# One block for the token stage and the experts, with the first choice ranked by quarters of the tokens

### What does this kernel compute?

```python
# layer 0: one expert of 8 per token, and a shared expert
normed = _layernorm(x, ln_w, ln_b); xf = normed.reshape(-1, h)
logits = xf @ router_w
top_idx = jnp.argmax(logits, axis=-1)
top_score = jax.nn.sigmoid(jnp.max(logits, axis=-1))
for e in range(8):
    xe = xf * jnp.where(top_idx == e, top_score, 0.0)[:, None]
    routed += (silu(xe @ gate_w[e]) * (xe @ up_w[e])) @ down_w[e]
shared = silu(xf @ sh_gate) * (xf @ sh_up) @ sh_down
x = _layernorm(x + x + routed + shared)
# layer 1: no norm ahead of the router, the two best experts, gates = sigmoid(top_k values)
```

### Which lines change?

The two blocks become one, with no barrier between them. The logits lie in two banks that take turns, a quarter of the tokens (8 columns) in each, and are read there: the copy to an own tile is gone, and in layer 1 a masked copy, without the first choice, is written when a quarter is marked. For each quarter VectorE marks the first choice, keeps a running count along the columns, and TensorE adds the rank within the column and the counts of the columns before, by two small matmuls into a bank of its own. When all quarters are marked, the rows of each expert are known, and each quarter's positions are the rank plus the expert's base; GpSimd waits for each quarter by itself. The hidden tile of part 0 now comes behind the placement of all quarters, and the experts' numbers of the tiles behind that. Layer 1's second choice is placed as before, but for the mask. In the diff, helpers that only move (the token stage's own) and the declarations are left out; `first_placed` of quarter 0 comes ahead of the ranks of quarter 3.

```diff
+WHOLE = 2.0 ** 23
...
+    RUN = sb("RUN", [P, PIECES, NE, PN + 1])
+    INC = sb("INC", [P, PIECES, NE, PN + 1])
...
+    def logit(n, z=1):
+        at = 512 * (BANKS + n // PN % 2) + NE * (n % PN)
+        return ps[:, at:at + NE * z]
+
+    def ranks(q):
+        at = 512 * (6 + q % 2)
+        return ps[:, at:at + NE * PN].rearrange("p (e n) -> p e n", e=NE)
+
+    def ends():
+        return ps[:, 512 * BANKS + 256:512 * BANKS + 256 + NE]
+
+    def marked(q):
+        return RUN[:, q, :, 1:PN + 1]
...
-                pool.wait_ge(s_pos, c + 1)
                 for n in range(NT):
+                    if c == 0 and n % PN == 0:
+                        pool.wait_ge(s_pos, n // PN + 1)
+                    elif c and n == 0:
+                        pool.wait_ge(s_pos, PIECES + 1)
...
+            def mask(q):
+                nc.vector.scalar_tensor_tensor(k.LOG[:, :, columns_of(q)], marked(q), -BIG,
+                                               logit(PN * q, PN).rearrange("p (n e) -> p e n", e=NE),
+                                               ALU.mult, ALU.add).then_inc(s_free, 1)
+
+            def marks(q):
+                by_n = k.c("eight").unsqueeze(1).broadcast_to((P, PN, NE))
+                if q == 0:
+                    rlink(nc.vector.memset(RUN[:, 0, :, 0], 0.0))
+                else:
+                    rlink(nc.vector.tensor_copy(RUN[:, q, :, 0], INC[:, q - 1, :, PN]))
+                dve.wait_ge(t_lg, q + 1)
+                lg = logit(PN * q, PN).rearrange("p (n e) -> p n e", e=NE)
+                top = MX[0][:, columns_of(q)]
+                rlink(nc.vector.tensor_reduce(top, lg, AX_X, ALU.max))
+                rlink(nc.vector.tensor_tensor(BEST[:], lg, spread(top, NE), ALU.is_equal))
+                rlink(nc.vector.tensor_tensor(BEST[:], BEST[:], by_n, ALU.mult))
+                rlink(nc.vector.tensor_reduce(FIRST[:], BEST[:], AX_X, ALU.max))
+                rlink(nc.vector.tensor_tensor(marked(q).rearrange("p e n -> p n e"), by_n, spread(FIRST[:], NE), ALU.is_equal))
+                if choices > 1 and q < PIECES - 1:
+                    mask(q)
+                nc.vector.tensor_tensor_scan(INC[:, q].rearrange("p e n -> p (e n)"), k.c("run"),
+                                             RUN[:, q].rearrange("p e n -> p (e n)"), 0.0, ALU.mult, ALU.add
+                                             ).then_inc(s_run, 1)
+                if choices > 1 and q == PIECES - 1:
+                    mask(q)
+                dve.wait_ge(s_run, q + 1)
+
+            def rank_taken(q):
+                dve.wait_ge(s_rank, q + 1)
+                rlink(nc.vector.tensor_tensor(OWN[:], marked(q), ranks(q), ALU.mult))
+                nc.vector.tensor_reduce(RANK[:, columns_of(q)], OWN[:].rearrange("p e n -> p n e"), AX_X, ALU.add
+                                        ).then_inc(s_rk, 1)
+                dve.wait_ge(s_rk, q + 1)
+
+            def bases():
+                dve.wait_ge(s_ends, 1)
+                rlink(nc.vector.tensor_scalar(ROWS[:], ends(), 1.0 / P, 0.5 - 0.5 / P, ALU.mult, ALU.add))
+                rlink(nc.vector.tensor_scalar(ROWS[:], ROWS[:], WHOLE, None, ALU.add))
+                rlink(nc.vector.tensor_scalar(ROWS[:], ROWS[:], WHOLE, float(P), ALU.subtract, ALU.mult))
+                rlink(nc.vector.tensor_tensor_scan(BASE0[:], k.c("ones2")[:, 0:NE], ROWS[:], 0.0, ALU.mult, ALU.add))
+                rlink(nc.vector.tensor_tensor(BASE0[:], BASE0[:], ROWS[:], ALU.subtract))
+
+            def first_placed(q):
+                rlink(nc.vector.tensor_tensor(OWN[:], marked(q), BASE0[:].unsqueeze(2).broadcast_to((P, NE, PN)), ALU.mult))
+                rlink(nc.vector.tensor_reduce(AT0[:], OWN[:].rearrange("p e n -> p n e"), AX_X, ALU.add))
+                nc.vector.tensor_tensor(k.POS[:, 0, columns_of(q)], RANK[:, columns_of(q)], AT0[:], ALU.add).then_inc(s_pos, 1)
+                dve.wait_ge(s_pos, q + 1)
+
...
+            def second_best():
+                dve.wait_ge(s_free, PIECES)
+                rlink(nc.vector.tensor_reduce(MX[1][:], k.LOG[:].rearrange("p e n -> p n e"), AX_X, ALU.max))
+                nc.vector.tensor_tensor(EQ[:], k.LOG[:], MX[1][:].unsqueeze(1).broadcast_to((P, NE, NT)), ALU.is_equal
+                                        ).then_inc(s_mx, 1)
+                dve.wait_ge(s_mx, 1)
...
-            best(0)
-            gate(0)
+            if norm:
+                rlink(nc.vector.tensor_tensor(VAR[:], k.RSTD[:], k.RSTD[:], ALU.mult))
+                nc.vector.tensor_scalar(VAR[:], VAR[:], -EPS, 1.0 + EPS, ALU.mult, ALU.add).then_inc(t_var, 1)
+                for u in range(UNITS):
+                    tokens_normed(u)
+                dve.wait_ge(t_xf, UNITS)
+            ids(0)
+            marks(0)
+            marks(1)
+            rank_taken(0)
+            marks(2)
+            rank_taken(1)
+            gated(0, 0, slice(0, NT // 2))
             scaled(0, 0)
+            marks(3)
+            rank_taken(2)
+            bases()
+            first_placed(0)
+            rank_taken(3)
+            for q in range(1, PIECES):
+                first_placed(q)
+            gated(0, 1, slice(NT // 2, NT))
             hidden(0)
-            place(0)
             tile_experts(0)
...
+                if u == 2:
+                    pe.wait_ge(s_pos, 1)
+                    if choices > 1:
+                        pe.wait_ge(s_free, PIECES)
...
+            def logits(u):
+                pe.wait_ge(t_kept, u + 1)
+                q = u // 2
+                if u % 2 == 0 and q >= 2:
+                    pe.wait_ge(*((s_free, q - 1) if choices > 1 else (s_run, q - 1)))
...
+            def ranked(q):
+                pe.wait_ge(s_run, q + 1)
+                if q >= 2:
+                    pe.wait_ge(s_rk, q - 1)
+                nc.tensor.matmul(ranks(q), k.c("ahead"), marked(q), start=True, stop=False)
+                nc.tensor.matmul(ranks(q), k.c("ones"), INC[:, q, :, 0:PN], start=False, stop=True).then_inc(s_rank, 1)
+
+            def expert_rows():
+                pe.wait_ge(s_run, PIECES)
+                nc.tensor.matmul(ends(), k.c("ones"), INC[:, PIECES - 1, :, PN], start=True, stop=True).then_inc(s_ends, 1)
+
+            for u in range(UNITS):
+                turned_tokens(u)
+                if u:
+                    logits(u - 1)
+                if u >= UNITS - 2:
+                    ranked(u - UNITS + 2)
+            logits(UNITS - 1)
+            ranked(2)
+            expert_rows()
+            ranked(3)
             for u in range(PARTS):
...
-                if u == 0:
-                    count(0)
...
-                staged(nc, f"ffn_tokens{layer}", lambda sb, sem: ffn_tokens(nc, sb, ps, sem, k, layer), sems)
```

More of the change, by code:

```diff
@@ L42 @@
 CONST, CONST_W = columns([("ident", P), ("tri", P), ("ones", P), ("later", P), ("earlier", TT * T),
-                          ("ones2", NE * NT), ("ahead", P), ("eight", NE), ("m128", NT), ("tile", TILES), ("octal", TILES), ("slot", POOL), ("sel", TURNS * MH),
+                          ("ones2", NE * NT), ("ahead", P), ("eight", NE), ("m128", NT), ("tile", TILES), ("octal", TILES), ("slot", POOL), ("sel", TURNS * MH), ("run", NE * 9),
                           ("tid", NT + TILES)])
@@ L898, in ahead @@
         engine.sem_inc(s, by)
[L901 to L983, removed]
@@ L995 @@
 SECOND_BEST, SECOND_COUNT, SECOND_PLACE = 6, 6, 8
+BANKS, PIECES, PN = 4, 4, NT // 4
 def experts(nc, sb, ps, sem, dram, k, layer, choices):
@@ L1016, in experts @@
     HS = sb("HS", [P, STAGES, 2, T])
-    OH = [sb(f"OH{c}", [P, NE, NT]) for c in range(choices)]
+    OH1 = sb("OH1", [P, NE, NT])
     EQ = sb("EQ", [P, NE, NT])
+    VAR = sb("VAR", [P, NT])
+    XW = sb("XW", [P, SLOTS, 4, D])
+    BEST = sb("BEST", [P, PN, NE])
+    FIRST = sb("FIRST", [P, PN])
+    RUN = sb("RUN", [P, PIECES, NE, PN + 1])
+    INC = sb("INC", [P, PIECES, NE, PN + 1])
+    OWN = sb("OWN", [P, NE, PN])
+    RANK = sb("RANK", [P, NT])
+    AT0 = sb("AT0", [P, PN])
+    ROWS, BASE0 = sb("ROWS_E", [P, NE]), sb("BASE0", [P, NE])
+    norm = layer == 0
+    router = k.cf("router0" if norm else "router1")
     MX = [sb(f"MXR{c}", [P, NT]) for c in range(choices)]
@@ L1037, in experts @@
         "best_logit", "gate_tanh", "experts_marked", "counted", "placed", "tile_experts"))
+    t_var, t_rstd, t_xw, t_xf, t_tr, t_kept, t_lg = (sem(f"token_{n}") for n in (
+        "variance", "rstd", "weighted", "normed", "turned", "kept", "logits"))
+    s_run, s_free, s_rank, s_rk, s_ends = (sem(n) for n in (
+        "first_choice_marked", "logits_masked", "ranked", "rank_taken", "expert_rows"))
     s_rlink = sem("route_links")
@@ L1061, in stage, with counts, unit, tbank @@
         return ps[:, 1024 * (u % STAGES) + a:1024 * (u % STAGES) + z]
-    def counts(c, a=0, z=512):
-        return ps[:, 3072 + 512 * c + a:3072 + 512 * c + z]
+    def counts(a=0, z=512):
+        return ps[:, 3584 + a:3584 + z]
+    def unit(t, u):
```

(108 more changed lines are left out.)

### Where does the old version spend its time?

The page is one execution under the profiler, slowest core; times in us unless marked ns, Lnnn a source line. Parts: engine busy times, 40 slices in busy tenths (PEclk is TensorE's granted clock), DMA queues, the critical chain, the costliest instruction groups (busy, mean ns, idle before and its releaser), DMA issues. The chain is left out here.

```text
span 1062.4 us, 25235 instructions
## 1 busy us (share of the span) xinstructions
PE 878.1 (83%) x8753; PEld 718.8 (68%) x8753; DVE 714.3 (67%) x1936; ACT 507.1 (48%) x1055; POOL 480.2 (45%) x668
## 2 busy tenths in 40 slices
PE   6699999999986988991668888888886987999940
PEld 5578788888864878991445555555554877999940
DVE  6478889888974664565587777777751356566546
ACT  3344554445531212662636666666664211666524
POOL 4020122112221156564574666676521077777763
PEclk9999999999985589996778999999998688999975
DMA  8420000000000012323672233223100012333515
GB/s 304 175 126 1 0 0 0 0 0 0 0 0 1 13 35 60 91 77 94 161 128 45 48 58 58 50 52 63 34 4 1 0 49 73 96 99 100 172 49 155
DMA packets 65130, 65.75 MB, mean 62 GB/s; under 512 B 12448, under 2 KB 57632, under 8 KB 63984
## 3 DMA queue, kind: packets, MB, share of 16 engines
q1 hardware_dynamic: 52080, 44.13, 15.8%
q0 software_dynamic: 12960, 20.37, 7.2%
HBM read 27.41 MB, written 24.03 MB: 48 GB/s over the span
## 5 line engine op out<-in xcount | busy, mean ns | idle before, releaser
L1762 DVE TENSOR_REDUCE attention_MXA<-ps 128x4 f32<-128x1024 f32 x128 | 154.9, 1223 | 47.4 <-PE ps L1914 47.1
L1829 ACT ACTIVATE XNT<-ps 128x512 f32<-128x512 f32 x256 | 140.6, 596 | 77.6 <-PE ps L1917 76.3
L1109 POOL DMA_INDIRECT by_token<-experts_ZS,experts_ID x117 | 113.0, 965 | 51.9 <-DVE experts_ZS L1243 33.0
L1103 POOL DMA_INDIRECT sorted<-experts_ZS,POS x96 | 94.4, 984 | 91.2 <-DVE POS L1181 62.5
L1381 PE MATMUL ps<-experts_XGT,experts_WC 128*128 128x128 f32 x936 | 125.2, 278 | 0.2 <-DVE experts_XGT L1230 0.2
L1593 POOL DMA_DIRECT2D ROWS<-QK x192 | 108.1, 566 | 35.0 <-issue 10.2
L1381 PEld LDWEIGHTS ps<-experts_XGT,experts_WC 128*128 128x128 f32 x936 | 115.3, 194 | 0.5 <-DVE experts_XGT L1230 0.5
L1905 PE MATMUL ps<-ROWS 50*128 50x256 bf16 x512 | 105.3, 286 | 12.3 <-DMA ROWS<-QK 8.6
L1909 PE MATMUL ps<-ROWS 53*128 53x256 bf16 x512 | 101.3, 276 | 0.7 <-ACT XNT L1829 0.5
L1914 PE MATMUL ps<-SI,DL 64*128 64x64 bf16 x1024 | 97.4, 195 | 0.0
L1917 PE MATMUL ps<-SI,DL 64*128 64x64 bf16 x1024 | 93.7, 190 | 0.0
(11 more groups left out here) (295 smaller groups left out, 2190.1 us busy)
## 6 DMA issues: line engine op xcount, KB each, us to landing
sorted<-Z SPq DMA_DIRECT2D x3, 2580.0 KB, 13.5
experts_XG<-sorted SPq DMA_DIRECT2D x117, 64.5 KB
ROWS<-QK SPq DMA_DIRECT2D x192, 32.0 KB
ROWS<-QK POOLq DMA_DIRECT2D x192, 32.0 KB, 8.2
W<-w SPq DMA_DIRECT2D x2, 2304.0 KB, 15.6
experts_ZS<-by_token SPq DMA_DIRECT2D x6, 512.0 KB, 5.5
WD<-wd SPq DMA_DIRECT2D x2, 1152.0 KB, 19.8
X<-x SPq DMA_DIRECT2D x4, 512.0 KB, 5.6
```

What stands on the lines that cost most here:

```text
L1103: nc.gpsimd.indirect_dma_start(out=xs[c], out_offset=bass.IndirectOffsetOnAxis(ap=k.POS[:, c, n:n + 1], axis=0), in_=ZS[c][:, n], in_offse ...
L1109: nc.gpsimd.indirect_dma_start(out=ys[c], out_offset=bass.IndirectOffsetOnAxis(ap=ID[:, g:g + 1], axis=0), in_=OG[:, g % RING, 0:D], in_of ...
L1762: nc.vector.tensor_reduce(MX[:, p].rearrange("p t (b a) -> p b t a", b=2)[:, :, :, m], ps[:, 1024 * (m % 2):1024 * (m % 2) + 1024].rearran ...
L1829: nc.scalar.activation(PR[:, h // 4 % 2, other % 4], bank(1, h), ACT.Exp, scale=BASE[other % 2]).then_inc(s_ex, 1)
```

### How fast was the old version?

| What | us |
|---|---|
| median of 3 runs | 1065.31 |
| the profiled execution, its own time | 1064.26 |
| its span in the profile | 1062.4 |
| TensorE matmuls busy | 878.1 |
| VectorE busy | 714.3 |
| GpSimd busy | 480.2 |
| layer 0: first token transpose, last logits issued from | 346.06, 363.47 |
| layer 0: last shared part added, first tile of the experts | 421.26, 422.83 |
| layer 1: first token transpose, last logits issued from | 818.07, 834.72 |
| layer 1: last shared part added, first tile of the experts | 905.70, 906.17 |

### What was expected?

It took the path from logits to experts' tiles, alternating between engines, as the bound. Second layer 3 plus 0.5 us, first layer about 1 plus 1.61, together 6.1 us; it predicted 1059.5 us, 80% range 1053 to 1067.

### Did it help?

New time over old: 0.9971, so close to no change.

The changed kernel takes 1062.07 us (median of 20 runs, 1059.70 to 1064.07), the kernel before in the same comparison 1064.95 us. The ratio is 0.9971, with a 95% interval of 0.9963 to 0.9980: 2.9 us or 0.3% faster, where 5.8 were forecast against the 1065.3 us known then. The profiled execution took 1061.97 us, its span is 1060.1 us.

The account below looks back on a forecast made before the run.

Parts of the forecast that it names:

- Marking, ranking and placing a quarter behind the last logits: First layer, VectorE: some 15 operations of 0.2 to 0.3 us, about 4 us to the first placed quarter, against 11.4.
- The stall at the third quarter's logits: First layer: TensorE stalls about 2 us, as the logits' bank waits for first marks made after all tokens are normed.
- The two rankings ahead of the last logits: Ahead of the last logits: eight small ranking matmuls on TensorE add about 1.4 us.
- the first send: GpSimd's sends of rows start about 4 us earlier in the first layer and 6 us earlier in the second.
- The wait for a hidden tile: TensorE's 3.48 us wait behind the placement; in the second layer it disappears, worth 3 us together with slow work.
- the half-clock stretch behind it: TensorE, clocked down after the hidden-tile wait; in the second layer the clock holds, within the 3 us of wait and slow work.
- The fear that TensorE would stay at half clock through three gate-ups: Strongest counter-case, both layers: stall and short matmuls make each gate-up 1.86 us longer, costing 11 us, ending near 1070.
- The 1.61 us wait for rows goes: First layer, start of the experts: TensorE's 1.61 us wait for the sorted rows disappears.
- I let the shared expert set the experts' start: After the earlier sends, the shared expert, not the sends, sets when the experts start.
- The first layer's stage was credited with about 2.6 us: First layer: about 1 us left of the shared chain's gain after the late logits, and the 1.61 us row wait.
- The second layer was credited with 3.5 us: Second layer: 3 us of hidden-tile wait and slow work, plus 0.5 for the mask moved away.

### Why was the prediction right in kind and too large?

The forecast was 1059.5 us, 5.8 below the 1065.3 measured before, with a range of 1053 to 1067 that holds the 1062.07 us. (Its terms add up to 6.1 us, which would be 1059.2.) The change made the kernel 2.9 us faster, half of that.

**In the profiled runs the two routing stages won 7.1 us, because the first choice is placed sooner and the sends start earlier, and a term that the sum left out took 4.0 us back: the change also adds 72 columns of constants, which shift every long-lived tile behind them by 288 bytes per partition and slow the attention's row copies.** Added alone to the kernel before, the unused columns took it from 1064.7 to 1068.8 us. TensorE's wait for the copies at the attention's start was 8.6 us before and 12.6 us after the change, and 12.8 us with the constant alone. With the shift filled up to 512 bytes the wait was 7.8 us and the time 1064.9 us, so it is the position that costs, not the load of more constants. The constant stands in a table of columns that the diff as printed leaves out, but `k.c("run")` shows its use; I priced operations and waits and never the place of tiles. How much of the missing 2.9 us (5.8 less 2.9) this explains is less sure: taken out of the changed kernel again, the shift gave back 1.1 us and, filled up, 1.9 us, as told below.

**What the two routing stages won was forecast well, where the tiles lie alike.** The forecast was 6.1 us. Three pairs of kernels, before and changed, have their tiles in the same place, and in their profiled runs the two stages together took 5.9 us less (no constant in either, the pattern being built on the chip), 5.9 (the constant in both) and 3.9 (the constant and the padding in both). By the whole times the three pairs differ by 3.7 us (1064.71 to 1060.98), 6.8 (1068.83 to 1062.07) and 4.7 (1064.87 to 1060.22), and in the profiled runs the stretch between the two stages, which the change leaves as it is, took 2.3 us more, 0.5 less and 1.5 less in the changed kernel of each pair.

- Marking, ranking and placing a quarter behind the last logits: forecast about 4 us for what took 11.4; measured 4.0 between the same points (371.66 to 375.65). The stall at the third quarter's logits was forecast at 2 us and is 1.86 us. The two rankings ahead of the last logits delay them by 1.8 us (365.54 to 366.43 and 368.85 to 369.73), forecast 1.4. Counted from the stage's first transpose, the first send comes 3.5 us earlier in the first layer and 5.7 in the second, forecast 4 and 6.
- The wait for a hidden tile (3.48 us in the first layer, 3.60 in the second) and the half-clock stretch behind it: gone, as forecast, in both layers. From 380 to 388 us the granted clock is 1.00, the full level, and was 0.58. The fear that TensorE would stay at half clock through three gate-ups did not come true: the first two took 4.97 us together, against 3.75 for one at half clock. The granted clock was 0.50 from 374.69 to 377 us and 0.94 from there to 379.64.
- "The 1.61 us wait for rows goes": this step failed. The wait is 1.70 us. I let the shared expert set the experts' start, since the sends begin earlier; but the first send found only four blocks of tokens scaled, the scaling of the next four had stayed behind the whole placement in VectorE's program, and GpSimd stood for 2.06 us. With that one scaling moved ahead the stall is gone, the experts start right behind the last shared part, and the kernel takes 1059.7 us, 1.4 to 2.3 us less, not clear of chance. The first layer's stage was credited with about 2.6 us and won 2.07.
- The second layer was credited with 3.5 us and won 5.05 in this pair of profiled runs, and 3.8, 3.7 and 2.6 in the three pairs with tiles alike. But it won them by another engine than I named. The last shared part is added 7.5 us earlier after the stage's first token (80.1 us, was 87.6), and the end comes only 5.05 earlier. In the kernel before and in the changed one GpSimd runs 142 indirect DMAs (32 and 32 sends, 78 returns) in one row, mostly 1.26 us from start to start, from the first send to the last return, 847.15 to 1028.71 us in the changed kernel, with no gap over 0.4 us but the stall of 2.06, while VectorE copies the last tile out at 1018.02. So the end moves with GpSimd's first send, 5.7 us earlier, and not with TensorE.

**What stays open.** Taking the shift out of the changed kernel gave back 1.1 us (pattern built on the chip) and 1.9 us (padded), not the 4.1 that adding it cost the kernel before, though the wait shrank by 4.4 and 4.5 us. Part of that is lost again where the clock rises. From the first use of the copies to the second layer's first token the changed kernel took 269.35 us; of four kernels without the shift two took 272 us and two 270, and in the slower two PEclk reached full some 24 to 25 us after that use, against 20 in the faster and in the changed kernel (worked out from PEclk in stretches of 2 us). Why it rises later in some was not settled, and the intervals of some 0.13% each way leave 1.4 us to chance. Nor is it known why the second layer took 1.2 to 1.3 us more in the two changed kernels without the shift (240.5 us) than in the changed kernel. The Trainium skill says in "TensorE: Matmul & The Clock Gate", Part 1, that how many matmuls run at half clock before the rise differs from run to run of one kernel; the traces here show such a scatter between kernels, and no kernel was traced twice.

### What carries over to other kernels?

Read a diff for what it moves in memory, too: a new constant, load or tile ahead of long-lived ones shifts them all, and a stage that the change doesn't touch can lose what the changed one wins. Look at where the sources and targets of many small DMAs start: at multiples of 512 bytes these were fast, 288 bytes further they were slow, and padding brought the speed back. Try the new constant by itself. And when an engine works in a steady row (here GpSimd, 142 DMAs), what counts is when the row begins and whether it has a gap, not when the busier engine is ready.

### What did the runs show of the hardware that was not expected?

Where the tiles of a row copy start changes its speed. These copies move pieces of 256 bf16 numbers (512 bytes per row). The program puts their source at byte 85504 of the partition and their target at 153088 before the change, both multiples of 512, and 288 bytes further after it, 32 bytes past a multiple of 256. With the shift the hardware queue was busy 17.5 to 17.6% of the span in three kernels, without it 15.8 to 16.0% in four, for the same 52080 packets, and the wait that the copies end was 11.7 to 12.8 us against 7.8 to 8.6. The packet records of the traces show which packets are slower: those of 512 bytes on the hardware queue between 515 and 800 us, in the attention, took 64 to 68 ns each on average with the shift and 46 to 47 without it (13008 packets in every kernel), while the 16688 of the same size elsewhere took 30.5 to 31.0 ns in all seven kernels, and the 14976 of 516 bytes, which load the experts' rows, 36 to 37. Whether it is the place of the source or of the target that counts was not told apart, as both always moved together. The Trainium skill says in "DMA: Bandwidth & Descriptors", under "How a descriptor splits into AXI transactions", that a piece that doesn't start at a multiple of 256 bytes begins with a transaction from the boundary below it, whose unused bytes still cost. The traces agree with its direction; no run here tried 256 against 512.
